# Smaller transfers between convolution groups, and an opening layernorm with five blocks turned ahead

## The chip, the core and the metric

One core of a Trainium2 chip runs the kernel. The time is device microseconds of one execution; for the kernel before it is the median of three runs. PE is TensorE, DVE is VectorE, ACT is ScalarE, POOL is GpSimd, and SP is SyncE, which issues almost all transfers.

## The reference

The input is four images of 128 channels and 64 x 64 pixels in float32. Cut to what matters:

```python
def conv_part(x):                       # x: layernorm over channels of the image
    qkv = conv1x1(x, w_qkv)             # 128 -> 384 channels
    agg = conv5x5(qkv, w_dw, groups=384)
    agg = conv1x1(agg, w_pw, groups=48) # 8 channels in, 8 out
    t = heads(concatenate([qkv, agg]))  # 32 heads of 8
    q, k, v = relu(t.q), relu(t.k), t.v
    kv = k.T @ [v, 1]                   # per head
    out = (q @ kv)[:, :-1] / ((q @ kv)[:, -1:] + 1e-15)
    return conv1x1(out, w_proj) * scale + bn_beta

x = x + conv_part(layernorm_c(x))
t = tokens(x)
t = t + top2_of_16_experts(layernorm_t(t))
```

## The kernel before, in words

Five programs, one for each engine, run side by side and wait for each other's semaphores by hand. The order on each engine is written out; nothing reorders it.

**Opening.** SP loads image 0 as one transfer (`load_image`, L313). The weights of q, k, v (`w_qkv`), the 5x5 taps (`w_dw`) and the grouped 1x1 (`w_pw`) are first reordered in DRAM (L318 to L324) and then loaded (L326 to L328). `pw_turned` is the 1x1 weights turned element by element. Eight setup loads count on one semaphore. The layernorm of image 0 runs in eight blocks of 512 tokens. For each block PE turns channels to tokens (`ln_turn`, L643), DVE makes the statistics (`ln_stats`, L691) and factors (`ln_factors`, L701), ACT the square root (`ln_deviation`, L675) and the normalised values into the single buffer `tok` (`ln_norm`, L679), PE turns them back (`ln_back`, L655), and ACT and DVE in turn copy them into `xn` (`ln_out`, L663). PE keeps two blocks ahead, in two banks of PSUM (L809 to L814). DVE then makes the taps (L1318), POOL spreads them to windows (L578), and SP stores the windows (L350).

**First halves.** `first_half_pe(b)` (L849) makes q, k and v of image b in 24 products (L857), which ACT and DVE evacuate alternately (L1119, L1346), and then runs attention over its own 16 heads: a key-value loop (L734), numerators (L750), turning back and projection (L768). The layernorm of image b+1 runs along with the numerators (`ahead`). SP stores q, k and v of the image as three transfers (`store_conv_in`, L339).

**Convolution.** There are 48 groups of channels for each image, 192 in all. One group is four products (L844), with operands in a ring of four buffers (`band` from `windows`, L368; `patch` from `conv_in`, L369). For each group `serve` (L377) waits for PE's last product of group g, loads group g + 4, waits for the evacuation and stores the result to `conv_out` (L386). PE runs one group at a time among its other work (`convolve`): the groups of image b are made during the attention over image b+1 and later, 32 groups for each half.

**Second halves.** `second_half_pe(b)` (L876) runs attention over the aggregated heads. SP loads k, v and q of them as three transfers (`load_agg`, L372) into the space of q, k and v. Layernorm, gate logits and routing of the tokens run along, and POOL scatters token rows.

After that come the experts (L944 to L1002) and the sum over each token's two experts.

The order of SP's queue around the change, before:

```python
next_image(0); store_conv_in(0, range(3))        # after the windows
next_image(1)                                    # waits for the layernorm of image 1
for g in range(RING): load_group(g)
for b in range(1, B):
    first = (b - 1) * PER_STAGE
    if b > 1 and b + 1 < B: next_image(b)        # loads all of image b + 1
    early = 6 if b == B - 1 else 16
    serve(first, first + early)
    for j in range(3):
        store_conv_in(b, (j,)); serve(first + early + j, first + early + j + 1)
```

Of the kernel before, what the change touches and what calls it, by code (L numbers as in the profile page):

```python
# [40 lines left out]
STEP_OF_QKV = 4  # L41
PER_STAGE = 32
# [13 lines left out]
def build(nc, x, w_qkv, w_dw, w_pw, w_proj, bn_gamma, bn_beta, gate_w, gate_b, w1, w2, w3, out):  # L56
# [6 lines left out]
    w_order = nc.dram_tensor("w_order", [3, C, C], F32, kind="Internal").ap()  # L63
    dw_order = nc.dram_tensor("dw_order", [3, C, KS * KS], F32, kind="Internal").ap()
    pw_turned = nc.dram_tensor("pw_turned", [DIM, 3 * C], F32, kind="Internal").ap()
    pw_order = nc.dram_tensor("pw_order", [3, C, DIM], F32, kind="Internal").ap()
    windows = nc.dram_tensor("windows", [3 * C, PT, TW * BW * 2], F32, kind="Internal").ap()

    with ExitStack() as ctx:
# [142 lines left out]
        w_rows = w_qkv.rearrange("(h j d) c a b -> j h (d c a b)", h=HEADS, j=3)  # L212
        dw_rows = w_dw.rearrange("(h j d) a y x -> j h (d a y x)", h=HEADS, j=3)
# [98 lines left out]
        def _(sp):  # L312
            def load_image(b):  # L313
                sp.dma_start(xin, x_chan[:, bass.ds(b, 1)].rearrange("c a h w -> c (a h w)")).then_inc(sm("x_in"), 16)

            load_image(0)

            sp.dma_start(pw_turned, w_pw.rearrange("n i a b -> i (n a b)"), allow_slow_non_contiguous=True)\  # L318
                .then_inc(sm("pw_turned"), 16)
            sp.dma_start(w_order.rearrange("j (h d) c -> j h (d c)", h=HEADS), w_rows).then_inc(sm("ordered"), 16)  # L320
            sp.dma_start(dw_order.rearrange("j (h d) t -> j h (d t)", h=HEADS), dw_rows).then_inc(sm("ordered"), 16)
            sp.wait_ge(sm("pw_turned"), 16)
            for j in range(3):
                sp.dma_start(pw_order[j].rearrange("(h i) o -> h i o", h=HEADS), pw_rows[j]).then_inc(sm("ordered"), 16)  # L324
            sp.wait_ge(sm("ordered"), 16 * 5)
            sp.dma_start(dw, dw_order.rearrange("j c t -> c j t")).then_inc(sm("setup_in"), 16)  # L326
            sp.dma_start(pw, pw_order.rearrange("j c o -> c j o")).then_inc(sm("setup_in"), 16)
            sp.dma_start(wrow, w_order.rearrange("j o c -> o j c")).then_inc(sm("setup_in"), 16)  # L328
# [3 lines left out]

            sp.dma_start(gw[:, :], gate_w).then_inc(sm("setup_in"), 16)
            sp.dma_start(gb[:, :], gate_b.rearrange("(a e) -> a e", a=1).broadcast_to([128, E])).then_inc(sm("setup_in"), 16)
# [4 lines left out]
            def store_conv_in(b, kinds):  # L339
# [3 lines left out]
                for j in kinds:  # L343
                    sp.dma_start(conv_in[kind_rows(j), :, bass.ds(b * OG, OG)], qkv[:, j])\
                        .then_inc(sm("conv_in_stored"), 16)
# [6 lines left out]
            def next_image(b):  # L352

                sp.wait_ge(sm("ln_turned"), b * NB + NB)
                sp.wait_ge(sm("x1_filled"), b * NPOS + NPOS)
                load_image(b + 1)

            next_image(0)
            store_conv_in(0, range(3))
# [12 lines left out]
            def load_agg(b, kinds):  # L372
                for j in kinds:
                    sp.dma_start(agg[:, j], conv_out[kind_rows(j), :, bass.ds(b * AG, AG)])\
                        .then_inc(sm("agg_kv_in" if j else "agg_q_in"), 16)
# [17 lines left out]
            next_image(1)  # L393
            sp.wait_ge(sm("band_stored"), 16 * 3)
            sp.wait_ge(sm("conv_in_stored"), 16 * 3 * 2)
            for g in range(RING):
                load_group(g)
            for b in range(1, B):
                first = (b - 1) * PER_STAGE
                if b > 1 and b + 1 < B:  # L400
                    next_image(b)
                early = 6 if b == B - 1 else 16
                serve(first, first + early)
# [3 lines left out]
                serve(first + early + 3, first + (PER_STAGE if b < B - 1 else 18))  # L407

# [3 lines left out]
            sp.wait_ge(sm("conv_in_stored"), 16 * 3 * (B + 1))  # L412
            all_stored(GROUPS)
            load_agg(0, (1,))
            serve(at, at + 2)
            load_agg(0, (2,))
            serve(at + 2, at + 6)
            load_agg(0, (0,))
            serve(at + 6, (B - 1) * PER_STAGE)

            for b in range(B - 1):
# [6 lines left out]
                load_agg(b + 1, (1,))  # L428
                serve(mid, mid + 2)
                load_agg(b + 1, (2,))  # L430
                late = max(first + 26, all_made)
                serve(mid + 2, late)
                pause(sp, sm("num_done1"), (b + 1) * UNITS)
                all_stored(all_made)
                load_agg(b + 1, (0,))
                if b < B - 2:
                    serve(late, first + PER_STAGE + 2)

# [80 lines left out]
        def _(pool):  # L519
# [36 lines left out]
            pool.sem_inc(sm("conv_in_stored"), 16 * 3)  # L556
# [6 lines left out]
            def fill(b):  # L563
                pool.wait_ge(sm("x_in"), b * 16 + 16)
# [78 lines left out]
        def ln_turn(pe, c, n):  # L643
            if n == 0:
                pe.wait_ge(sm("x_in"), c * 16 + 16)
            if ln_bank(c, 0) == ln_bank(c, 1):
                if n:
                    pe.wait_ge(sm("ln_normed"), c * NB + n)
            else:
                after(pe, "ln_normed", c * NB + n - 1)  # L650
# [4 lines left out]
        def ln_back(pe, c, n):  # L655
            pe.wait_ge(sm("ln_normed"), c * NB + n + 1)

            after(pe, "ln_out_dve" if n % 2 else "ln_out_act", c * (NB // 2) + (n + 1) // 2)
            for q in range(4):
                last = nc.tensor.transpose(ps[:, ln_back_bank(c), q * 128:(q + 1) * 128], tok[:, q], ident[:])  # L660
            last.then_inc(sm("ln_back"), 1)

        def ln_out(eng, copy, c, n):  # L663

            eng.wait_ge(sm("ln_back"), c * NB + n + 1)
            rows = ps[:, ln_back_bank(c), :].rearrange("p (k r q d e) -> p r d e k q", k=4, r=2, d=2, e=2)
# [46 lines left out]
        def attention_pe(pe, half, b, convolve, between=None, ahead=None, along=None):  # L713
# [59 lines left out]
            else:  # L773
                pe.wait_ge(sm("agg_q_in"), b * 16 + 16)
# [32 lines left out]
        def _(pe):  # L807
            pe.wait_ge(sm("ln_const"), 2)
            for n in range(2):  # L809
                ln_turn(pe, 0, n)  # L810
            for n in range(NB):
                ln_back(pe, 0, n)
                if n + 2 < NB:
                    ln_turn(pe, 0, n + 2)  # L814
# [3 lines left out]
            for j in range(3):  # L818
                nc.tensor.transpose(ps[:, 7, 128 * j:128 * j + 128], wrow[:, j], ident[:]).then_inc(sm("w_turned"), 1)
            for s in range(2):  # L820
                nc.tensor.transpose(ps[:, 6, 128 * s:128 * s + 128], wprow[:, s], ident[:]).then_inc(sm("w_turned"), 1)
# [54 lines left out]
            def second_half_pe(b, earlier, convolve):  # L876
                pe.wait_ge(sm("agg_kv_in"), b * 32 + 32)
# [204 lines left out]
        def _(act):  # L1082
# [12 lines left out]
            nc.scalar.copy(wqkv_t[:, :, :], ps[:, 7, 0:384].rearrange("p (j c) -> p j c", j=3)).then_inc(sm("w_ready"), 1)  # L1095
# [17 lines left out]
            def first_half_act(b, ahead, evacuate):  # L1113

                act.wait_ge(sm("conv_in_stored"), b * 48 + 48)
# [527 lines left out]
```

## Time and profile before

| | us |
|---|---|
| runs of the kernel before | 1583.13, 1589.35, 1587.46 |
| their median | 1587.46 |
| the profiled execution's own time | 1577.32 |
| its span, first to last instruction | 1575.4 |
| PE busy | 1304.8 (83%) |
| DVE busy | 673.7 (43%) |
| ACT busy | 602.4 (38%) |
| POOL busy | 594.9 (38%) |
| transfers of SP's queue | 46.9% of 16 DMA engines |

Busy time is the time in which an engine has an instruction under way. It is an average over stages with different limits: the opening, three first halves with convolution, four second halves, the experts (from 1035 us on) and the last sums. All rows below are of the profiled execution.

### The profile page before, as it was taken

How to read it: one execution, taken by the hardware profiler on the slowest of the kernel's cores; microseconds unless marked ns; L12 is line 12 of the kernel's file. 1: busy time of each engine (PE TensorE's matmuls, PEld its weight loads, DVE VectorE, ACT ScalarE, POOL GpSimd, SP SyncE). 2: the span in 40 equal slices, each digit the busy share in tenths (PEclk: the TensorE clock that was granted, in tenths of full speed). 3: DMA queues.
4: the chain of work that ended last, by engine and by line, in shares of the span. 5: the costliest groups of instructions: out<-in, count | busy, mean ns of one | idle time of the engine just before them, and what ended most of it. 6: DMA issues, size and time to landing. Idle time of an engine off the chain costs nothing.

```text
span 1575.4 us, 29560 instructions
## 1 busy us (share of the span) xinstructions
PE 1304.8 (83%) x8185; PEld 1114.2 (71%) x8186; DVE 673.7 (43%) x1944; ACT 602.4 (38%) x1343; POOL 594.9 (38%) x660
## 2 busy tenths in 40 slices
PE   2787988897897998998999877278888889999844
PEld 2374877586676787886787765177877789999832
DVE  3464235223531314436436366633333334444466
ACT  2354324232432222433433435154554446666400
POOL 3522000200000000003754767757777776666600
PEclk9998999998999999999999989589999999999955
DMA  6553396449448957658768634333322233322299
GB/s 60 203 181 123 124 261 191 139 153 276 128 150 263 327 163 260 194 166 266 230 186 260 206 103 154 103 82 107 92 85 84 84 92 89 87 84 81 62 314 326
DMA packets 222324, 257.59 MB, mean 164 GB/s; under 512 B 28569, under 2 KB 186959, under 8 KB 220830
## 3 DMA queue, kind: packets, MB, share of 16 engines
q1 hardware_dynamic: 205342, 222.67, 46.9%
q0 software_dynamic: 16896, 33.86, 6.3%
q8 instruction: 43, 0.70, 0.2%
q14 instruction: 43, 0.35, 0.1%
HBM read 154.12 MB, written 103.61 MB: 164 GB/s over the span
## 4 chain that ended last, share of the span: by engine, by line
PE 63%; DMA 9%; DVE 8%; issue 7%; SPq 5%; POOL 4%; ACT 4%; POOLq 0%; DVEq 0%; ACTq 0%
PE ps L844 19%; PE ps L964 10%; PE ps L857 6%; PE ps L974 4%; PE ps L734 4%; DMA arena<-conv_in 4%; PE ps L750 4%; PE ps L768 3%; POOL expert_out L610 2%; SPq L368 2%; DMA arena<-expert_out 2%; PE ps L720 2%; PE ps L724 2%; DMA expert_out<-arena 2%; PE ps L903 2%
## 5 line engine op out<-in xcount | busy, mean ns | idle before, releaser
L597 POOL DMA_INDIRECT rows_dram<-arena x256 | 250.7, 979 | 559.6 <-DVE arena L1471 474.0
L844 PE MATMUL ps<-arena 128*128 128x256 f32 x1536 | 394.8, 392 | 48.7 <-DMA arena<-conv_in 44.0
L844 PEld LDWEIGHTS ps<-arena 128*128 128x128 f32 x1536 | 290.6, 201 | 100.6 <-DMA arena<-conv_in 50.1
L610 POOL DMA_INDIRECT expert_out<-arena x272 | 268.1, 985 | 116.1 <-issue 90.0
L964 PE MATMUL ps<-arena 128*128 128x128 f32 x2176 | 268.9, 277 | 0.0
L964 PEld LDWEIGHTS ps<-arena 128*128 128x128 f32 x2176 | 255.5, 193 | 1.6 <-issue 0.7
L1560 DVE TENSOR_TENSOR arena<-arena,ps 128x512 f32<-128x512 f32 x136 | 93.5, 688 | 243.3 <-ACT arena L1187 231.3
L1192 ACT COPY arena<-arena 128x512 f32 x272 | 168.2, 618 | 59.8 <-DVE arena L1547 27.0
L1187 ACT ACTIVATE arena<-ps 128x512 f32<-128x512 f32 x136 | 81.2, 597 | 177.1 <-PE ps L964 177.1
L974 PE MATMUL ps<-arena 128*128 x1088 | 144.0, 275 | 0.4 <-issue 0.4
L974 PEld LDWEIGHTS ps<-arena 128*128 128x128 f32 x1088 | 132.3, 192 | 0.6 <-issue 0.6
L570 POOL TENSOR_TENSOR x<-arena,cols 128x256 f32<-128x256 f32 x64 | 44.5, 742 | 227.2 <-DMA arena<-in_x_dram 196.7
L750 PEld LDWEIGHTS ps<-arena 128*128 128x128 f32 x512 | 81.8, 202 | 42.6 <-DVE arena L1254 25.9
L750 PE MATMUL ps<-arena 128*128 128x144 f32 x512 | 91.1, 306 | 23.6 <-DVE arena L1254 19.4
L1048 ACT ACTIVATE arena<-ps,cols 128x32 f32<-128x32 f32 x128 | 37.5, 293 | 169.1 <-PE ps L750 168.6
L857 PE MATMUL ps<-arena,wqkv_t 128*128 128x512 f32 x192 | 95.9, 651 | 3.4 <-issue 2.7
L949 PE MATMUL ps<-ident,arena 128*128 128x128 f32 x272 | 55.9, 288 | 51.0 <-DMA arena<-rows_dram 42.9
L1111 ACT ACTIVATE arena<-ps 128x256 f32<-128x256 f32 x96 | 37.2, 388 | 157.8 <-PE ps L844 157.8
L1339 DVE TENSOR_SCALAR arena<-ps 128x256 f32<-128x256 f32 x64 | 27.1, 424 | 134.2 <-PE ps L844 134.1
L768 PE MATMUL ps<-arena,wproj_t 128*128 128x512 f32 x128 | 70.0, 629 | 12.9 <-ACT arena L1055 12.6
L949 PEld LDWEIGHTS ps<-ident,arena 128*128 128x128 f32 x272 | 31.2, 143 | 63.7 <-issue 33.1
L734 PEld LDWEIGHTS ps<-arena 128*128 128x128 f32 x552 | 71.4, 191 | 5.6 <-issue 3.2
(162 smaller groups left out, 1616.1 us busy)
## 6 DMA issues: line engine op xcount, KB each, us to landing
arena<-windows SPq DMA_DIRECT2D x192, 256.0 KB, 3.2
conv_in<-arena SPq DMA_DIRECT2D x12, 2312.0 KB, 13.8
arena<-conv_in SPq DMA_DIRECT2D x192, 144.5 KB, 3.2
conv_out<-arena SPq DMA_DIRECT2D x192, 128.0 KB, 2.9
arena<-conv_out SPq DMA_DIRECT2D x12, 2048.0 KB, 9.7
arena<-rows_dram SPq DMA_DIRECT2D x272, 65.0 KB
arena<-expert_out SPq DMA_DIRECT2D x32, 512.0 KB, 5.3
arena<-in_x_dram SPq DMA_DIRECT2D x4, 2048.0 KB, 8.5
```

The source lines that it names most:

```text
L597: nc.gpsimd.indirect_dma_start(rows_dram[:, :], bass.IndirectOffsetOnAxis(ap=slot[:, b % 2, k, t:t + 1], axis=0), tokrows[:, b % 2, t], No ...
L610: nc.gpsimd.indirect_dma_start(expert_out[:, :], bass.IndirectOffsetOnAxis(ap=xrow[:, u, k, C:C + 1].bitcast(I32), axis=0), yr[:, u % YRIN ...
L734: last = nc.tensor.matmul(ps[:, 6, 0:130], kt[:, n % 2, q], vt[:, n % 2, q, 0:130], start=(n == 0 and q == 0), stop=(n == nk - 1 and q == ...
L750: last = nc.tensor.matmul(num_rows(half, b, m)[:, q], query(2 * m + q), bd, start=True, stop=True)
L768: nc.tensor.matmul(ps[:, proj_bank(half, b, n), :], wproj_t[:, half], oc[:, n % 2], start=True, stop=True)\
L844: product = nc.tensor.matmul(ps[:, g % 2, 0:AG], band[:, u, dy * PT * BW * 2 + dx:(dy + 1) * PT * BW * 2:2], grid[:, dy:dy + GA, dx:dx + G ...
L857: nc.tensor.matmul(ps[:, 2 + n % 4, :], wqkv_t[:, j], xn[:, 2 * two:2 * two + 2], start=True, stop=True)\
L949: last = nc.tensor.transpose(ps[:, 7 - 3 * (u % 2), k * 128:(k + 1) * 128], xrow[:, u, k, 0:C], ident[:])
L964: last = nc.tensor.matmul(ps[:, 2 * (u % 2) + n // 2, at_col:at_col + 128], w_up[:, u % 2, k, n * 128:(n + 1) * 128], xt[:, u % 2, k], sta ...
L974: last = nc.tensor.matmul(ps[:, 6 - u % 2, k * C:(k + 1) * C], hid[:, u % HRING, n * 256 + k * 128:n * 256 + (k + 1) * 128], w_all[:, 2 * ...
L1192: last = nc.scalar.copy(w_up[:, u % 2, k], w_all[:, bass.ds(at_w, 2 * HID)])
L1560: nc.vector.tensor_tensor(hid[:, u % HRING], gs[:, u % 2], ps[:, 2 * (u % 2) + 1, :], ALU.mult)\
```

## The change

Image 0 comes in four parts, each on a semaphore of its own. PE turns five blocks ahead, in six banks, and the turned-back blocks use two banks. The weights of q, k, v and the taps are loaded straight from their tensors, the three reorderings in DRAM but `pw_turned` are gone, and the taps' eight loads have their own semaphore (`taps_in`); DVE evacuates the projection's weights ahead of the taps. The next images come in four parts with three conv groups between, q, k and v are stored in halves with one group between, and aggregated values are loaded in halves with two or more groups between. The windows are stored after q, k and v of image 0, and the first four groups are loaded without the wait for image 1.

```diff
+X_IN = 16 * PT
-        SETUP_LOADS = 8
+        SETUP_LOADS = 6
+        TAP_LOADS = 8
         def ln_bank(c, n):
-            return 4 if c > 1 else 4 + 3 * (n % 2)
-        def ln_back_bank(c):
-            return 7 if c > 1 else 0
+            return n % 6 if c == 0 else 4 + 3 * (n % 2) if c == 1 else 4
+        def ln_back_bank(c, n):
+            return 6 + n % 2 if c == 0 else 7 if c > 1 else 0
...
-            load_image(0)
-            sp.dma_start(pw_turned, w_pw.rearrange("n i a b -> i (n a b)"), allow_slow_non_contiguous=True)\
-                .then_inc(sm("pw_turned"), 16)
-            sp.dma_start(w_order.rearrange("j (h d) c -> j h (d c)", h=HEADS), w_rows).then_inc(sm("ordered"), 16)
-            sp.dma_start(dw_order.rearrange("j (h d) t -> j h (d t)", h=HEADS), dw_rows).then_inc(sm("ordered"), 16)
-            sp.wait_ge(sm("pw_turned"), 16)
...
+            for i in range(PT):
+                part = slice(i * PT * GA * PT * PT, (i + 1) * PT * GA * PT * PT)
+                sp.dma_start(xin[:, part], x_chan[:, 0:1].rearrange("c a h w -> c (a h w)")[:, part]).then_inc(sm(f"x_first{i}"), 16)
             for j in range(3):
+                sp.dma_start(wrow[:, j], w_rows[j]).then_inc(sm("setup_in"), 16)
...
+            sp.dma_start(pw_turned, w_pw.rearrange("n i a b -> i (n a b)"), allow_slow_non_contiguous=True)\
+                .then_inc(sm("pw_turned"), 16)
+            for j in range(3):
+                sp.dma_start(dw[:, j], dw_rows[j]).then_inc(sm("taps_in"), 16)
...
+            sp.wait_ge(sm("pw_turned"), 16)
+            for j in range(3):
+                sp.dma_start(pw[:, j], pw_rows[j]).then_inc(sm("taps_in"), 16)
...
+            def store_conv_in(b, j, i):
+                half = slice(i * NPOS // 2, (i + 1) * NPOS // 2)
                 sp.wait_ge(sm("qkv_act"), (b + 1) * (QKV // 2))
                 sp.wait_ge(sm("qkv_dve"), (b + 1) * (QKV // 2))
+                sp.dma_start(conv_in[kind_rows(j), half, b * OG:(b + 1) * OG], qkv[:, j, half])\
+                    .then_inc(sm("conv_in_stored"), 16)
...
+            def load_between(b, j, first, past):
+                mid = (first + past) // 2
+                load_agg(b, j, 0)
+                serve(first, mid)
+                load_agg(b, j, 1)
+                serve(mid, past)
...
-            next_image(1)
             sp.wait_ge(sm("band_stored"), 16 * 3)
...
+                if b + 1 < B:
+                    next_image(b)
+                    for i in range(PT):
+                        load_image(b + 1, i)
+                        serve(first + 3 * i, first + 3 * i + 3)
+                    serve(first + 12, first + early)
...
                 for j in range(3):
-                    store_conv_in(b, (j,))
-                    serve(first + early + j, first + early + j + 1)
+                    for i in range(2):
+                        store_conv_in(b, j, i)
+                        serve(first + early + 2 * j + i, first + early + 2 * j + i + 1)
...
-            load_agg(0, (1,))
-            serve(at, at + 2)
-            load_agg(0, (2,))
-            serve(at + 2, at + 6)
-            load_agg(0, (0,))
-            serve(at + 6, (B - 1) * PER_STAGE)
+            load_between(0, 1, at, at + 4)
+            load_between(0, 2, at + 4, at + 8)
+            load_between(0, 0, at + 8, (B - 1) * PER_STAGE)
...
         def ln_turn(pe, c, n):
+            if c == 0 and n % 2 == 0:
+                pe.wait_ge(sm(f"x_first{n // 2}"), 16)
+            if c and n == 0:
+                pe.wait_ge(sm("x_in"), c * X_IN)
+            ring = 6 if c == 0 else 2 if c == 1 else 1
+            if n >= ring:
+                pe.wait_ge(sm("ln_normed"), c * NB + n + 1 - ring)
...
-            for n in range(2):
+            for n in range(5):
                 ln_turn(pe, 0, n)
             for n in range(NB):
                 ln_back(pe, 0, n)
-                if n + 2 < NB:
-                    ln_turn(pe, 0, n + 2)
+                if n + 5 < NB:
+                    ln_turn(pe, 0, n + 5)
...
+            dve.wait_ge(sm("w_turned"), 5)
+            nc.vector.tensor_copy(wproj_t[:, :, :], ps[:, 5, 0:256].rearrange("p (s c) -> p s c", s=2))\
+                .then_inc(sm("w_ready"), 1)
             dve.wait_ge(sm("taps_ready"), 1)
+            dve.wait_ge(sm("taps_in"), 16 * TAP_LOADS)
```

The later images' aggregated values (`load_agg(b + 1, ...)`) are split in the same way: k at group `mid`, v at `mid + 4`, q at `late`. POOL's `fill(0)`, which adds the bias to image 0, now waits for the four parts.

## Rows read from the trace of the kernel before

**Rows 1.** The page's chain of work that ended last, shares by line

```profile
PE ps L844 19%; PE ps L964 10%; PE ps L857 6%; PE ps L974 4%; PE ps L734 4%; DMA arena<-conv_in 4%; PE ps L750 4%; PE ps L768 3%; POOL expert_out L610 2%; SPq L368 2%; DMA arena<-expert_out 2%; PE ps L720 2%; PE ps L724 2%; DMA expert_out<-arena 2%; PE ps L903 2%
```

**Rows 2.** Waits of PE, whole run: total us, times, longest

```profile
PE ps L844 <- DMA arena<-conv_in: 44.0, 14, 5.8
...
PE ps L652 <- DMA arena<-in_x_dram: 8.8, 1, 8.8
```

**Rows 3.** Waits of PE in 208.9 to 283.5, 460 to 560, 560 to 925 us

```profile
PE ps L844 <- DMA arena<-conv_in: 10.0, 2, 5.7
...
PE ps L844 <- DMA arena<-conv_in: 10.3, 4, 4.9
...
PE ps L844 <- DMA arena<-conv_in: 13.7, 6, 3.7
```

**Rows 4.** Timeline of SP's queue, image 1: start, us in issue, line

```profile
209.85 0.55 SPq L344 DMA_DIRECT2D conv_in<-arena  x1
...
225.54 6.36 SPq L368 DMA_DIRECT2D arena<-windows  x1
```

**Rows 5.** The page's DMA issues: KB each, median us from issue to landing

```profile
arena<-windows SPq DMA_DIRECT2D x192, 256.0 KB, 3.2
conv_in<-arena SPq DMA_DIRECT2D x12, 2312.0 KB, 13.8
arena<-conv_in SPq DMA_DIRECT2D x192, 144.5 KB, 3.2
conv_out<-arena SPq DMA_DIRECT2D x192, 128.0 KB, 2.9
...
arena<-expert_out SPq DMA_DIRECT2D x32, 512.0 KB, 5.3
```

**Rows 6.** Windows: length, busy us of engines, granted clock, DMA share, GB/s

```profile
78.50:98.00 19.50, 18.02 (x156) 17.47 (x156) 7.75 (x15) 11.10 (x28) 11.21 (x16) 1.00 0.99 321
208.90:283.50 74.60, 60.29 (x305) 49.69 (x305) 34.55 (x144) 27.28 (x88) 0.00 (x0) 0.90 0.81 239
209.80:242.00 32.20, 22.21 (x111) 18.23 (x109) 13.43 (x55) 9.61 (x29) 0.00 (x0) 0.87 1.08 297
229.20:236.00 6.80, 4.43 (x12) 3.71 (x13) 0.00 (x0) 0.56 (x2) 0.00 (x0) 0.58 1.09 315
478.20:493.00 14.80, 7.45 (x49) 6.62 (x49) 2.41 (x4) 2.58 (x7) 0.00 (x0) 1.00 1.07 336
```

**Rows 7.** Timeline of the opening: start, us, engine, line, idle before

```profile
13.50 1.51 ACT L683 ACTIVATE arena<-ps,arena 128x128 f32<-128x128 f32 x4 [0.25 <-DVE arena L706]
...
42.63 1.12 PE L660 MATMUL ps<-ident,arena 128*128 128x128 f32 x4 [3.31 <-ACT arena L683]
43.54 1.06 PE L652 MATMUL ps<-ident,arena 128*128 128x128 f32 x4
44.64 0.89 DVE L694 BATCH_NORM_STATS2 arena<-ps 128x6 f32<-128x128 f32 x4 [2.81 <-PE ps L652]
46.16 0.16 DVE L706 SCALAR_TENSOR_TENSOR arena<-arena 128x4 f32<-128x4 f32 x1
46.30 0.75 ACT L672 COPY arena<-ps 128x128 f32<-128x128 f32 x4
46.92 1.54 ACT L683 ACTIVATE arena<-ps,arena 128x128 f32<-128x128 f32 x4
49.73 1.50 ACT L683 ACTIVATE arena<-ps,arena 128x128 f32<-128x128 f32 x4 [1.27 <-PE ps L660]
51.16 2.51 DVE L1318 TENSOR_TENSOR arena<-arena 128x200 f32<-128x200 f32 x3
54.09 1.22 PE L857 MATMUL ps<-arena,wqkv_t 128*128 128x512 f32 x1 [0.62 <-ACT wqkv_t L1095]
```

**Rows 8.** Timeline of SP's queue at the opening

```profile
1.25 0.89 SPq L318 DMA_DIRECT2D pw_turned<-in_L_conv_w_pw_dram  x1
...
36.49 1.88 SPq L324 DMA_DIRECT2D pw_order<-pw_turned  x3
```

More of the change, by code:

```diff
@@ L370, in load_group, with load_agg @@
                     .then_inc(sm(f"group_in{u}"), 16)
[L372 to L375, printed above, removed]
+            def load_agg(b, j, i):
+                half = slice(i * NPOS // 2, (i + 1) * NPOS // 2)
+                sp.dma_start(agg[:, j, half], conv_out[kind_rows(j), half, b * AG:(b + 1) * AG])\
+                    .then_inc(sm("agg_kv_in" if j else "agg_q_in"), 16)
+            def load_between(b, j, first, past):
[4 more added lines that the diff above has]
+                serve(mid, past)
             def serve(first, past):
@@ L399, in _ @@
                 first = (b - 1) * PER_STAGE
-                if b > 1 and b + 1 < B:
+                early = 6 if b == B - 1 else 16
+                if b + 1 < B:
                     next_image(b)
-                early = 6 if b == B - 1 else 16
-                serve(first, first + early)
+                    for i in range(PT):
+                        load_image(b + 1, i)
+                        serve(first + 3 * i, first + 3 * i + 3)
+                    serve(first + 12, first + early)
+                else:
+                    serve(first, first + early)
                 for j in range(3):
-                    store_conv_in(b, (j,))
-                    serve(first + early + j, first + early + j + 1)
-                serve(first + early + 3, first + (PER_STAGE if b < B - 1 else 18))
+                    for i in range(2):
+                        store_conv_in(b, j, i)
+                        serve(first + early + 2 * j + i, first + early + 2 * j + i + 1)
+                serve(first + early + 6, first + (PER_STAGE if b < B - 1 else 18))
             at = (B - 2) * PER_STAGE + 18
@@ L563, in fill @@
             def fill(b):
-                pool.wait_ge(sm("x_in"), b * 16 + 16)
+                if b:
+                    pool.wait_ge(sm("x_in"), b * X_IN)
+                else:
+                    for i in range(PT):
+                        pool.wait_ge(sm(f"x_first{i}"), 16)
                 for pos in range(NPOS):
@@ L656, in ln_back @@
             pe.wait_ge(sm("ln_normed"), c * NB + n + 1)
-            after(pe, "ln_out_dve" if n % 2 else "ln_out_act", c * (NB // 2) + (n + 1) // 2)
+            if c == 0:
+                after(pe, "ln_out_act" if n % 2 else "ln_out_dve", n // 2)
+            else:
+                pe.wait_ge(sm("ln_out_dve" if n % 2 else "ln_out_act"), c * (NB // 2) + (n + 1) // 2)
             for q in range(4):
-                last = nc.tensor.transpose(ps[:, ln_back_bank(c), q * 128:(q + 1) * 128], tok[:, q], ident[:])
+                last = nc.tensor.transpose(ps[:, ln_back_bank(c, n), q * 128:(q + 1) * 128], tok[:, q], ident[:])
             last.then_inc(sm("ln_back"), 1)
@@ L1094, in _ @@
             act.wait_ge(sm("w_turned"), 5)
-            nc.scalar.copy(wqkv_t[:, :, :], ps[:, 7, 0:384].rearrange("p (j c) -> p j c", j=3)).then_inc(sm("w_ready"), 1)
+            nc.scalar.copy(wqkv_t[:, :, :], ps[:, 4, 0:384].rearrange("p (j c) -> p j c", j=3)).then_inc(sm("w_ready"), 1)
             at_group = [0]
```

83 lines of the change are left out of this document (33 added, 50 removed).

## The prediction

> **What bounds the kernel now.** I read the chain of waits first. Most of what ended last is TensorE (PE), and its largest line is L844, the grouped convolution [rows 1], so the question is what PE waits for. The waits of PE answer it: the convolution's operand loads, 44.0 us in 14 waits, are its longest wait of all, and the first image costs it 8.8 us before the first instruction [rows 2]. By stretch these 44 us are 10.0 us in image 1's numerators (image 2's stretch gives 9.9, row not shown), 10.3 us around image 3's stores and the first loads of aggregated values (2.8 of them there), and 13.7 us in the later loads of aggregated values [rows 3]; that is all 44. The queue of SP tells why: in image 1 the three stores of q, k and v are issued from 209.85 us on, one conv group served between two of them, and a 256 KB operand load then sits 6.36 us in its issue behind the third [rows 4]. One store is 2312 KB [rows 5]. The link is full meanwhile: 297 GB/s at a busy share of 1.08 over 209.8 to 242.0 us, against 321 GB/s where only stores run. After a stall the granted clock is 0.58 over 229.2 to 236.0 us, so most of that stretch is at 1.2 and not 2.4 GHz [rows 6].
>
> The other place is the opening: PE is idle most of the first 54 us, while the layernorm of image 0 goes round a loop of four engines [rows 7].
>
> **A. The layernorm of image 0.** Today block n+2 is turned only after block n is normalised, and VectorE (DVE) puts the statistics of n+2 ahead of the factors of n+1. So one step is: turn back (42.63), turn of the next block (43.54), statistics (44.64), factors (46.16), on every second block a copy out of 0.75 on ScalarE (ACT), normalise (46.92) [rows 7]. From the first normalise at 13.50 to the eighth at 49.73 that is 36.2 us for seven steps. With five blocks turned ahead, statistics no longer wait for PE. What stays is the single buffer `tok`: normalise, turn back, normalise. The last step shows it with no turn in it: 46.92 to 49.73, 2.81 us. Three of the seven steps also carry the 0.75 us copy. 7 x 2.81 + 3 x 0.75 = 21.9 us, a gain of 14.3. DVE's own work per block (0.89 statistics, some 0.4 aggregates, 0.35 factors, 0.88 copy every second block) is some 2.1 us, under that.
>
> The start also moves. Image 0 lands whole just before 8.8 us now [rows 2]; of four parts of 512 KB the first is enough for the first two turns. No row shows such a load on an idle queue. A 128 KB transfer lands 2.9 us after issue and a 512 KB one, among others, 5.3 [rows 5]. I take 4.2, nearer the second because the size is the same; issued at 0.8 it is there at 5.0, and the gain is 8.8 - 5.0 = 3.8 us (bounds 2.7 to 5.1). The later parts are there before PE's fifth turn needs the third. So the QKV of image 0 could start 18 us earlier, at 36 and not 54.09 us.
>
> Not all of it stays, because of an added wait: DVE waits for the taps' loads, and behind it are the three multiplies of 2.51 us [rows 7] and all its QKV evacuations, which PE needs from its sixth product on. POOL's window copies follow the multiplies, with room until ACT's attention. The taps need `pw_turned`, whose wait ended at 36.49 us though it was issued at 1.25 [rows 8]. It will sit behind four parts of x and six weight loads, issued near 5.7 (ten issues of some 0.5 us). If it takes as long from its issue, it ends at 40.9; if its time runs from the end of x (8.8 to 36.5, 27.7 us), x and the weights end near 10 and it ends near 38; if the reordering of `w_qkv` beside it, gone now, held it up, it may end near 30, an estimate. I take 38, since x stands ahead of it in the queue as before. The three `pw` loads then issue (1.88 us [rows 8]) and land (some 2 us): 41.7. Multiplies end at 44.2, the first copy at 44.9; PE wanted it at 36 + 6.8 = 42.8. That loses 2 us, or 3 with a slow restart. **A gains 15 us** (bounds 7 and 18.5). The first 60 us of attention over image 0 hold no convolution, so this shift passes whole to image 1.
>
> **B. Stores of images 1 and 2.** One step of the queue is today a store and one group's traffic (256 + 144.5 + 128 KB): 2.91 MB, 9.8 us at 297 GB/s. PE wants a group every 3.8 us: the stretch from 208.9 to 283.5 us holds 16 groups [rows 6], and its 74.6 us less 10.0 of stalls less 4.3 lost at the low clock (half of PE's 4.43 busy us in 229.2 to 236.0 and of as much after the second stall) make 60.3. Three steps fall 3 x 6.0 = 18 us behind; the stalls were 10, so four buffers cover 8. Afterwards six steps of 1.73 MB, 5.8 us each, fall 6 x 2.0 = 12 us behind: 4 us are left uncovered. PE's early groups go faster than 3.8 us, so I take 5 in pieces under 3 us. Such a piece cost no clock: the stretch from 478.2 to 493.0 us, with a stall of 2.46 us in it, was granted 1.00 [rows 6]. 14.3 - 5 - 1 for what I don't see: **8 us each, 16** (bounds 3 and 14 each; a loss is excluded, since the bytes are the same and a group's load has less ahead of it).
>
> **C. Image 3.** The same, in the key-value loop at 3.5 us a group: stalls of 7.5 us (10.3 less 2.8) and 1.3 of clock; the lag falls from 18.9 to 13.8 us, so some 5 to 7 come back. **6 us** (3 to 8.7).
>
> **D. Aggregated values.** Loads of 2 MB become halves with two groups between. The stalls there are the 13.7 us of [rows 3] and the 2.8 before them, with 4.7 of clock worked out as in B: 21 us. A half is 3.5 us of link at 300 GB/s, two groups 3.6; PE takes 6 to 7 us for two groups, so nothing piles up. I take 18 (bounds 10 and 21), since the last half is issued four groups later than now; PE needs it ten groups after that.
>
> **Edits at nothing.** Parts of x for images 2 and 3: 512 KB every third group, in QKV and key-value loops, where none of the 44 us of stalls lies; if that cover is gone, each costs 1.8 us at 297 GB/s. Windows stored after q, k, v of image 0: the group loads they hold up are due some 20 us later. Group loads ahead of the wait for image 1's layernorm: no stall was there. 37 more transfers on SP (12 stores, 12 of aggregated values, 12 of x, one of setup) at some 0.55 us of issue each: SP waits for PE most of the time; uncovered, 20 us.
>
> The sum is 15 + 16 + 6 + 18 = 55 us. Against the profiled execution, 1577.32 us (a span of 1575.4 and 1.9 around it), that is 1522. This execution is 10 us under the median of the runs, so I forecast 1587.5 - 55 = **1533 us**.
>
> A rule speaks against the change. Landing times grow far slower than the bytes (128 KB in 2.9 us, 256 KB in 3.2) and the stores' stretch with its small loads keeps 297 of 321 GB/s [rows 5, 6], which speaks for transfers that overlap. The Trainium skill, DMA: Bandwidth & Descriptors (Bandwidth; Anatomy of one DMA), asks for at least 1 MiB a transfer and puts a fixed cost of about 2.0 us on each; the parts of x are half of that size. By that figure, an estimate, 37 more transfers would cost up to 74 us if nothing covered them, and the kernel would end some 20 us later than before; by the rows they cost nothing. No run here shows yet which; the third rival prices it from rows.
>
> **The rivals.**
> - *The link stays the bound.* The bytes are the same and the link is already full at 297 GB/s; stalls come back as many small ones, with the low clock. For it: share 1.08 in the stores' stretch. Against: in the rest of the stage the link has room (239 GB/s over it), so it is order and not volume. A 15, B 4, C 2, D 8: 29 us, **1558**.
> - *The taps come late.* If `pw_turned` ends at 50, DVE resumes near 57 and PE loses 14 of A's 18: 4 + 40, **1543**.
> - *Slower: transfers that don't overlap.* Place: SP's queue among the conv groups. A 128 KB store needs 2.9 us, 2.5 beyond its bytes at 321 GB/s; if each added transfer pays that in front of a group load and the stalls stay, 9 of the 37 eat A and the measurable bound besides ((15 + 7.9) / 2.5). With 18 exposed: +45 - 15, **1617**. Against: the long issue of 6.36 us shows a full queue, not a drained one.
> - *It doesn't do what it says.* Another engine holds the loop of image 0, and the halves reach the link back to back, since SP issues them while PE is stalled: under 8 us, **1583**. Against: 2.81 us in the last step.
>
> **Numbers.** My forecast with its parts has 0.64, the full link 0.17, late taps 0.11, no effect 0.05, slower 0.03. About 0.5%, 7.9 us, is what a measurement can tell from no change. The first three are all faster: 0.92. All terms at their upper bounds give 77 us, 1510; at their lower 26, 1562; the first two rivals lie inside. 1510 to 1562 leaves out the last two and the corners.
>
> **What would show it.** In the profile after: the first turn near 5 us; normalise steps of about 3.1 us; QKV of image 0 from 36 us, with a DVE wait for the taps that ends near 42; waits of L844 for its loads at 10 to 15 us in total instead of 44.0, none above 3 us; no granted clock near 0.58 there; the stretch of image 1's numerators some 66 us instead of 74.6. I am wrong if the first normalise steps stay near 5 us, if `pw_turned` ends past 45, or if the waits of L844 stay above 25 us.

## The result and the profile after

The changed kernel takes 1528.19 us (median of four runs, 1524.11 to 1529.82) against 1587.49 us for the kernel before, measured beside it: a ratio of 0.9618, interval 0.9591 to 0.9645. The forecast was 1533. The profiled execution took 1524.11 us with a span of 1522.2, so 53.2 us less span than the one read before the change; the sum of the prediction was 55.

The page after, beside [rows 1, 5]: the chain's shares by line, then DMA issues (KB each, median us from issue to landing). L868 is the convolution, L881 the products of q, k and v.

```profile
PE ps L868 19%; PE ps L988 9%; PE ps L881 6%; PE ps L998 4%; DMA arena<-conv_in 4%; PE ps L758 4%; POOL expert_out L631 3%; PE ps L774 3%; PE ps L792 3%; DMA pw_turned<-in_L_conv_w_pw_dram 2%; DMA arena<-expert_out 2%; PE ps L744 2%; POOL rows_dram L618 2%; PE ps L748 2%; PE ps L927 2%
...
conv_in<-arena SPq DMA_DIRECT2D x24, 1156.0 KB, 10.0
...
arena<-conv_out SPq DMA_DIRECT2D x24, 1024.0 KB, 7.7
...
arena<-in_x_dram SPq DMA_DIRECT2D x16, 512.0 KB, 4.9
```

The chain is still PE's. Halving a store takes its landing from 13.8 to 10.0 us. One name is new: `pw_turned`, 2% of the chain. The waits of PE after (total us, times, longest) answer to [rows 2]:

```profile
PE ps L868 <- DMA arena<-conv_in: 21.5, 12, 2.9
...
PE ps L684 <- ACT arena L707: 13.2, 8, 2.3
...
PE ps L673 <- DMA arena<-in_x_dram: 4.9, 1, 4.9
...
PE ps L881 <- DVE arena L1371: 3.8, 1, 3.8
```

The convolution waits 21.5 us where it waited 44.0, for the first part of image 0 4.9 us instead of 8.8, and the added wait for the taps shows as 3.8 us. The timeline after (start, us, engine, line, idle before), the opening and then image 1's stores, answers to [rows 4, 7, 8]:

```profile
4.90 4.10 PE L673 MATMUL ps<-ident,arena 128*128 128x128 f32 x20 [4.90 <-DMA arena<-in_x_dram]
7.11 15.00 SPq L328 DMA_DIRECT2D arena<-in_L_conv_w_dw_dram  x3
9.56 1.50 ACT L707 ACTIVATE arena<-ps,arena 128x128 f32<-128x128 f32 x4 [0.26 <-DVE arena L730]
30.35 1.50 ACT L707 ACTIVATE arena<-ps,arena 128x128 f32<-128x128 f32 x4 [1.27 <-PE ps L684]
34.72 6.76 PE L881 MATMUL ps<-arena,wqkv_t 128*128 128x512 f32 x10 [0.62 <-ACT wqkv_t L1119]
39.62 1.83 SPq L333 DMA_DIRECT2D arena<-pw_turned  x3
43.69 0.92 DVE L1346 TENSOR_TENSOR arena<-arena 128x200 f32<-128x200 f32 x3 [9.13 <-DMA arena<-pw_turned]
45.27 18.27 PE L881 MATMUL ps<-arena,wqkv_t 128*128 128x512 f32 x38 [3.79 <-DVE arena L1371]
...
213.27 0.54 SPq L343 DMA_DIRECT2D conv_in<-arena  x1
213.86 3.90 SPq L374 DMA_DIRECT2D arena<-windows  x1
215.89 1.37 PE L868 MATMUL ps<-arena 128*128 128x256 f32 x4 [2.78 <-DMA arena<-conv_in]
219.12 0.55 SPq L343 DMA_DIRECT2D conv_in<-arena  x1
219.71 3.97 SPq L374 DMA_DIRECT2D arena<-windows  x1
227.32 2.08 PE L868 MATMUL ps<-arena 128*128 128x256 f32 x4 [2.86 <-DMA arena<-conv_in]
```

The eight normalise instructions run from 9.56 to 30.35: 20.8 us for seven steps, 2.97 each. QKV of image 0 starts at 34.72 instead of 54.09, stops after ten products, and resumes at 45.27 when DVE is past the taps. In image 1 a group's load still sits 3.9 us in its issue behind each of the last two half stores, and PE stands for 2.78 and 2.86 us. The windows after (columns as in [rows 6]):

```profile
192.60:261.40 68.80, 58.18 (x304) 47.70 (x305) 34.55 (x144) 27.38 (x88) 0.00 (x0) 0.95 0.89 247
217.00:227.00 10.00, 7.46 (x35) 6.00 (x33) 4.67 (x20) 3.79 (x13) 0.00 (x0) 0.84 1.09 300
227.30:230.50 3.20, 3.18 (x10) 2.80 (x11) 0.00 (x0) 0.11 (x1) 0.00 (x0) 0.53 1.08 234
261.40:398.40 137.00, 123.17 (x629) 97.46 (x629) 52.85 (x176) 47.27 (x134) 11.19 (x16) 0.98 0.67 191
363.90:367.00 3.10, 3.06 (x9) 2.71 (x10) 0.00 (x0) 0.00 (x0) 0.00 (x0) 0.52 1.10 222
461.80:465.00 3.20, 3.17 (x9) 2.57 (x10) 0.00 (x0) 0.00 (x0) 0.00 (x0) 0.60 1.10 246
519.96:857.80 337.84, 320.82 (x1881) 278.80 (x1881) 146.52 (x499) 125.99 (x318) 109.27 (x123) 0.99 0.71 223
612.00:619.00 7.00, 6.86 (x27) 6.04 (x28) 1.94 (x12) 1.50 (x5) 0.00 (x0) 0.54 0.58 197
```

Image 1's numerators last 68.8 us instead of 74.6. After three of the pieces of stall that are left (2.86 us before 227.32, 2.82 before 363.9, 1.94 before 461.8) the granted clock is 0.52 to 0.60: that is 1.2 GHz for most of these stretches. Not every piece costs clock: after 2.06 us before 351.3, 2.69 before 357.7 and a second 1.94 before 467.5 it is 1.00.

Starts of the stages, each the first instruction of its line in the timeline of PE (us; the last column is the experiment with the stores in quarters):

| stage starts | before | after | gained in the stage before it | stores in quarters |
|---|---|---|---|---|
| QKV of image 1 | 140.43 | 125.02 | 15.4 | 122.05 |
| QKV of image 2 | 283.49 | 261.42 | 6.7 | 248.73 |
| QKV of image 3 | 426.55 | 398.36 | 6.1 | 374.76 |
| second half of image 0 | 557.37 | 519.96 | 9.2 | 493.97 |
| second half of image 3 | 911.09 | 857.80 | 15.9 | 827.35 |

From there on the two profiles keep their distance, 53.3 us: experts and sums are as they were. Each column is one profile, and stages whose code is the same differ by some us between profiles (below).

### The profile page after: what moved, and what is told of

It is laid out like the page before. It is cut to its first block, busy times and chain, and to the rows that moved or that the text cites. A ratio compares the mean times of both kernels' runs of the same rounds, so it can differ in the third digit from the quotient of the medians.

```text
span 1522.2 us, 29612 instructions
## 1 busy us (share of the span) xinstructions
PE 1285.7 (84%) x8185; PEld 1100.2 (72%) x8186; DVE 672.7 (44%) x1944; ACT 602.6 (40%) x1343; POOL 594.7 (39%) x660
## 4 chain that ended last, share of the span: by engine, by line
PE 60%; DMA 11%; issue 8%; DVE 7%; POOL 6%; SPq 3%; ACT 3%; POOLq 0%; DVEq 0%; ACTq 0%
PE ps L868 19%; PE ps L988 9%; PE ps L881 6%; PE ps L998 4%; DMA arena<-conv_in 4%; PE ps L758 4%; POOL expert_out L631 3%; PE ps L774 3%; PE ps L792 3%; DMA pw_turned<-in_L_conv_w_pw_dram 2%; DMA arena<-expert_out 2%; PE ps L744 2%; POOL rows_dram L618 2%; PE ps L748 2%; PE ps L927 2%
## 5 line engine op out<-in xcount | busy, mean ns | idle before, releaser
L868 PE MATMUL ps<-arena 128*128 128x256 f32 x1536 | 387.5, 386 | 26.6 <-DMA arena<-conv_in 21.5
L868 PEld LDWEIGHTS ps<-arena 128*128 128x128 f32 x1536 | 286.1, 198 | 77.8 <-DMA arena<-conv_in 30.6
L881 PE MATMUL ps<-arena,wqkv_t 128*128 128x512 f32 x192 | 92.9, 633 | 7.1 <-DVE arena L1371 3.8
```

The lines of the kernel that those rows point to most:

```text
L868: product = nc.tensor.matmul(ps[:, g % 2, 0:AG], band[:, u, dy * PT * BW * 2 + dx:(dy + 1) * PT * BW * 2:2], grid[:, dy:dy + GA, dx:dx + G ...
L881: nc.tensor.matmul(ps[:, 2 + n % 4, :], wqkv_t[:, j], xn[:, 2 * two:2 * two + 2], start=True, stop=True)\
```

## The experiments

Each edit is made to the changed kernel. The first four ran beside the kernel before at 1586.3 us, the next four at 1587.82, the last four on a chip where the kernel before took 1576.19; so ratios are compared across sets, and times and stages within one. "Waits" are PE's waits of the convolution for its loads in the profile (21.5 us in the changed kernel).

**The opening alone.** Stores, aggregated values and images go whole, as before:

```diff
-                for i in range(2): store_conv_in(b, j, i); serve(...)
+                store_conv_in(b, j); serve(first + early + j, first + early + j + 1)
-            load_between(0, 1, at, at + 4)
+            load_agg(0, 1); serve(at, at + 2)
-                    for i in range(PT): load_image(b + 1, i); serve(...)
+                    load_image(b + 1); serve(first, first + early)
```

> Only the opening is changed (image 0 in four parts, five blocks turned ahead, weights loaded straight, windows stored after q, k and v); the later images, the stores of q, k, v and the aggregated values go whole, as in the kernel before. Theory of the sum (every part pays by itself): QKV of image 1 starts near 125 us as in the changed kernel, against 140.4 before; 15 us are gained against the kernel before, some 1572, and the waits of the convolution for its loads stay near 44 us. Rival (the opening's gain is taken back later, by loads that now meet the stores): the waits for loads grow beyond 50 us, and under 8 us are gained.

Measured: 1566.68 us, ratio 0.9874 (0.9828 to 0.9920), waits 53.2 us in 17 pieces, the longest 7.5. By the medians the opening keeps 19.6 us. In the profiles image 1 begins at 123.80, 16.6 us earlier, and the spans end 10.8 us apart; but the profiled execution of the kernel before was 10 us under its median. The rival is half right: waits do grow, by 9, and images 1, 2 and 3 take 145.1, 145.8 and 134.2 us instead of 143.1, 143.1 and 130.8. Most of A passes to the end; how much, between 10.8 and 19.6 us, these runs don't settle.

**Stores whole, all else changed.** The first pair of lines above.

> The changed kernel with q, k and v stored whole again, one group between. Theory (a store ahead of a group's load is what PE waits for): image 1 and 2 are each 6.5 us longer, image 3 some 6, the whole 19 us slower than the changed kernel, near 1547, with waits for loads near 44 - 14 - 5 = 38 us in total less what the halves of aggregated values save, so 27 to 35. Rival (the link is the bound, halves only spread the stalls): under 6 us slower.

Measured: 1549.07, ratio 0.9761 (0.9721 to 0.9802), 20.9 us slower than the changed kernel. The waits are 39.4 us in all, more than the 27 to 35 expected. From 125 to 500 us and from 500 to 900:

```profile
PE ps L865 <- DMA arena<-conv_in: 35.6, 7, 7.4
...
PE ps L865 <- DMA arena<-conv_in: 3.7, 3, 1.7
```

All of it lies in the stages with stores: image 1 takes 145.3 us (136.4 changed), image 2 146.0 (136.9), image 3 128.9 (121.6), and the second halves stay as they are.

**Aggregated values whole, all else changed.** The second pair of lines.

> The changed kernel with the aggregated values loaded whole again, where the kernel before loaded them. Theory: the 13.7 us of stalls of its second halves, the 2.8 us before them and the low clock after come back: 17 to 19 us slower than the changed kernel, near 1546. Rival (these stalls came from the stores of the first halves and from lag carried on): under 6 us slower.

Measured: 1548.48, ratio 0.9765 (0.9721 to 0.9809), 20.3 us slower. The same two stretches:

```profile
PE ps L861 <- DMA arena<-conv_in: 21.9, 9, 3.7
...
PE ps L861 <- DMA arena<-conv_in: 18.6, 8, 4.2
```

Here the second stretch grows, from 2.9 to 18.6 us. Image 2 stays as it is (137.2 us); image 1, whose code is the same, takes 139.1 (136.4); and image 3, which has the first of these loads, 128.8 (121.6). The edit undoes the size and the spacing of these loads together; which of the two counts here was not tried. Terms B with C, and D, act apart from each other: 19.6 + 20.9 + 20.3 is 60.8 against 59.3 measured for all together.

**Images whole, all else changed.** The third pair of lines.

> The changed kernel with images 1 to 3 loaded whole again. Theory (these loads lie where the link has room): within 3 us of the changed kernel, 1525 to 1531. Rival (a load of 2 MB ahead of a group's load stalls PE as a store does, 7 us for each of two images less three buffers of slack): 4 to 10 us slower, with new waits for loads between 125 and 160 us and between 261 and 295 us.

Measured: 1527.76, ratio 0.9613 (0.9564 to 0.9662), waits 22.4: no difference that can be told. Parts of the next x are an edit at nothing.

**Two blocks ahead instead of five**, the banks unchanged:

```diff
-            for n in range(5):
+            for n in range(2):
-                if n + 5 < NB: ln_turn(pe, 0, n + 5)
+                if n + 2 < NB: ln_turn(pe, 0, n + 2)
```

> The changed kernel with PE only two blocks ahead in the opening, everything else kept. Theory (turning ahead takes PE out of the loop, and the taps' wait takes back part of it): normalise steps return from 2.97 to about 5.2 us, QKV of image 0 starts some 15 us later, near 50 us, but the taps are there by then, so it runs in 24 and not 29 us: 10 us slower than the changed kernel, near 1538. Rival (image 0 in parts is what helped, the depth does nothing): under 3 us slower, steps near 3 us.

Measured: 1539.48, ratio 0.9697 (0.9654 to 0.9739), 11.3 us slower. Seven normalise steps take 36.6 us, 5.2 each, as expected and as in the kernel before. QKV of image 0 starts at 50.75, 16 us later, but takes 23.1 us instead of 28.8 since the taps are ready by then. So turning ahead is worth 16 us at the QKV and 11 at the end, because the taps were in the way.

**The turned weights written with 384 channels outermost**:

```diff
-sp.dma_start(pw_turned, w_pw.rearrange("n i a b -> i (n a b)"), ...)
+sp.dma_start(pw_turned.rearrange("i n -> n i"), w_pw.rearrange("n i a b -> n (i a b)"), ...)
```

> The changed kernel with the element-by-element turn of the 1x1 weights written with the 384 channels outermost and not the 8 inputs; the same 3072 elements, the same place in the queue. Theory (with 8 outermost only part of the DMA engines carry it): its wait ends near 25 us and not at 39.6, the taps are ready before QKV of image 0, which runs in 24 and not 28.8 us, 5 us faster than the changed kernel, near 1523. Rival (elements come at a fixed rate whatever the shape): the wait ends at 38 to 41 us, within 2 us.

Measured: 1523.24, ratio 0.9585 (0.9542 to 0.9628). SP's queue at the opening:

```profile
6.37 0.59 SPq L325 DMA_DIRECT2D pw_turned<-in_L_conv_w_pw_dram  x1
7.00 4.69 SPq L328 DMA_DIRECT2D arena<-in_L_conv_w_dw_dram  x3
...
18.85 2.54 SPq L333 DMA_DIRECT2D arena<-pw_turned  x3
```

The wait for `pw_turned` ends at 18.85 instead of 39.62, and the three tap loads behind it sit 4.69 us in their issue instead of 15.00. The Trainium skill, DMA: Bandwidth & Descriptors (Rules for kernel authors), says that the slowest dimension of the two access patterns sets how many of the 16 engines a transfer is spread over, and that an outer dimension under 16 confines it; here it was 8. The trace agrees in its direction, 20.8 us earlier, but does not show this as the cause. In the windows from 12 to 18 and from 18 to 24 us the busy share of the 16 DMA engines is 0.92 and 1.10 in the changed kernel, with 0 and 2 GB/s moved, and 0.23 and 0.28 here. That speaks for elements that each take longer rather than for engines left idle, and what makes them slow stays open. QKV of image 0 then takes 23.7 us and image 1 starts 4.1 us earlier than in the changed kernel.

**The taps' multiplies behind DVE's fifth evacuation**, which takes DVE's wait for the taps away from PE's path (`make_taps` holds the wait and the three multiplies):

```diff
                     nc.vector.tensor_copy(qkv_place(n), qkv_made(n)).then_inc(sm("qkv_dve"), 1)
+                    if b == 0 and n == 9:
+                        make_taps()
```

> The changed kernel with DVE's wait for the taps and their three multiplies moved behind its fifth QKV evacuation of image 0. Theory (the 5.2 us by which QKV of image 0 is longer than before, 28.8 against 23.6, are DVE's wait for the taps): QKV of image 0 ends near 58.5 us, all that follows is 5 us earlier, near 1523. Rival (QKV of image 0 is longer because of the low clock or because POOL and the transfers disturb it): it still takes 27 us or more, within 2 us of the changed kernel.

Measured: 1519.86, ratio 0.9589 (0.9534 to 0.9643). QKV of image 0 takes 22.4 us and image 1 starts 4.9 us earlier. So both ways round take the taps out of PE's path. How much that is worth in the median is not shown: the intervals of both overlap that of the changed kernel, and the loss is not the same in each execution. With the opening untouched, PE waited 3.8 us for DVE's first copy in the changed kernel, 1.9 in the next experiment, and not at all in two kernels on the last chip, where `pw_turned`'s wait ended at 35.8; image 1 started at 120.24 to 125.02 us in the eight profiles with this opening.

**Stores in quarters**, one group behind each:

```diff
-                half = slice(i * NPOS // 2, (i + 1) * NPOS // 2)
+                half = slice(i * NPOS // 4, (i + 1) * NPOS // 4)
-                    for i in range(2):
-                        store_conv_in(b, j, i); serve(first + early + 2 * j + i, ... + 1)
+                    for i in range(4):
+                        store_conv_in(b, j, i); serve(first + early + 4 * j + i, ... + 1)
```

> The changed kernel with q, k and v stored in quarters, still one group between two of them. Theory (a group's load waits for the bytes ahead of it in the queue): a step is 0.59 MB of store and 0.54 MB of a group, 3.8 us at 297 GB/s, as PE's pace, so waits for loads fall from 21.5 us to under 8 and the low clock goes with them: 10 us faster than the changed kernel, some 1518. Rival (each transfer has a cost of its own that is not covered, some 2 us): 36 transfers more, waits for loads grow, and it is 5 to 30 us slower.

Measured: **1495.26**, ratio 0.9429 (0.9383 to 0.9475): 33 us below the changed kernel. The theory had the sign and a third of the size, the rival the wrong sign (the quarters add 24 transfers, not the 36 it counted). In the profiles the difference is 30.7 us: 23.0 in images 1 to 3, where the edit acts, and 3.0 in the opening and 4.5 in the second halves, whose code is the same. SP's queue in image 1, one step:

```profile
210.28 0.54 SPq L343 DMA_DIRECT2D conv_in<-arena  x1
210.85 0.60 SPq L374 DMA_DIRECT2D arena<-windows  x1
211.50 1.11 SPq L375 DMA_DIRECT2D arena<-conv_in  x1
212.66 0.93 SPq L400 DMA_DIRECT2D conv_out<-arena  x1
213.69 0.54 SPq L343 DMA_DIRECT2D conv_in<-arena  x1
```

No issue among the stores of image 1 takes over 1.5 us, and this step takes 3.4 us, about what PE wants. The waits of PE over the run, and the windows of image 2's stage and of the second halves:

```profile
PE ps L868 <- DMA arena<-conv_in: 3.6, 4, 1.2
```

```profile
248.70:374.80 126.10, 120.78 (x629) 96.44 (x629) 52.79 (x176) 47.00 (x134) 11.13 (x16) 0.99 0.67 207
...
493.97:827.35 333.38, 317.57 (x1881) 276.15 (x1881) 146.07 (x499) 125.82 (x318) 108.93 (x123) 1.00 0.72 226
```

Image 2 shows where the gain is from: its waits were 8.5 us in the changed kernel and are none, and PE's busy time for the same 629 products falls from 123.17 to 120.78. That is 8.5 + 2.4 = 10.9 us, the whole difference of the stage (136.9 to 126.0). The part in PE's busy time, where the low clock shows, is a fifth of it.

**What in the quarters does it.** Two kernels take spread and size apart: halves with two groups behind each, and quarters in pairs, back to back, with one group behind the pair.

```diff
+                        serve(first + early + 4 * j + 2 * i, first + early + 4 * j + 2 * i + 2)      # halves, spread
...
+                        store_conv_in(b, j, 2 * i)                                                   # quarters, close
+                        store_conv_in(b, j, 2 * i + 1)
                         serve(first + early + 2 * j + i, first + early + 2 * j + i + 1)
```

> Stores stay in halves, with two groups behind each where the changed kernel has one. Theory (what PE still waited for is the lag of the queue per group: a half and one group are 1.73 MB, 5.8 us against 3.8 us a group; a half and two groups are 2.26 MB, 7.6 us against 7.6): nearly all that the quarters gave, 1495 to 1503, waits of the convolution for its loads 3 to 9 us. Rival (the size of the transfer that stands ahead of a group's load decides: 1156 KB ahead of each second load): 1510 to 1520, waits 12 to 18 us.

> Stores in quarters, but two quarters back to back and one group behind the pair, so the bytes between groups are those of the changed kernel. Theory (order and bytes between groups decide): 1525 to 1531 as the changed kernel, waits of the convolution 19 to 24 us. Rival 1 (smaller transfers help by themselves): below 1515. Rival 2 (each of the 24 added transfers, 18 of them among groups, pays 2.5 us that nothing hides): 1528 + 45 = 1573, or a part of that, above 1540.

Halves spread: 1496.86, ratio 0.9507 (0.9470 to 0.9545). Quarters close: 1517.44, ratio 0.9617 (0.9588 to 0.9647), beside 0.9618 for the changed kernel. PE's waits, of the one and then of the other:

```profile
PE ps L868 <- DMA arena<-conv_in: 3.9, 6, 1.2
```

```profile
PE ps L869 <- DMA arena<-conv_in: 17.6, 12, 3.0
```

On one chip, beside the same runs of before, the two stand 20.6 us apart. (Quarters close came in under the 1525 to 1531 us and the 19 to 24 us of waits expected; the kernel before takes 11 us less on that chip.) It is the bytes of stores per group that decide, not the size of one transfer: with the same spread, halves do about as well as quarters (128 us for images 1 and 2 each, 126 to 127 with quarters), though a whole half stands ahead of each second group's load; and with the same bytes per group twice as many transfers leave the ratio as it was. The Trainium skill, DMA: Bandwidth & Descriptors (Bandwidth), asks for at least 1 MiB a transfer; the quarters of 578 KB are under that, and here the runs show no price for it: in pairs, with the halves' bytes per group, they leave the ratio at 0.9617, and spread out they move 291 GB/s over image 1's numerators, against 247 with halves, since the numerators take less time.

**All three repairs together** (the weights with 384 outermost, the taps later, the stores in quarters), and then the aggregated values in quarters as well:

> Stores in quarters, the taps' multiplies behind the fifth evacuation of VectorE, and the turned weights written with 384 channels outermost, all three. Theory (each removes a wait in another place; the last two remove the same one, TensorE's wait for VectorE in the QKV of image 0): 1495.3 - 5 = 1490 us; QKV of image 0 in 22 to 23 us, waits of the convolution for its loads below 5 us. Rival (with the opening shorter, image 1 comes before its loads do, and gives it back as waits): 1495, waits above 7 us.

> As the first of this set, and the aggregated values loaded in quarters too, one group behind each. Theory: what is left of waits in the second halves (2.9 us in the changed kernel, with as much again of low clock) goes: 3 us below the first of this set, 1487. Rival (the last quarter comes later than the last half did, and TensorE waits for it): the second halves 2 to 6 us longer.

Measured: 1498.73, ratio 0.9514 (0.9480 to 0.9548), and 1493.31, ratio 0.9466 (0.9431 to 0.9501). Neither can be told from the spread halves beside them; the first of the two met neither its theory (1490) nor its rival (waits above 7 us; they are 3.9). By ratio the stores in quarters alone are the lowest of all, on another chip, but their interval overlaps that of the last. On this chip the opening had nothing left to repair: image 1 starts at 120.84 with the two repairs and at 120.24 without. With aggregated values in quarters the view of PE's waits has no wait for the convolution's loads left, yet the second halves up to image 3's last 335.9 us, 1.8 longer than in the kernel without them (334.1). Image 0's is 0.8 us shorter and image 1's 2.5 longer, and PE's timeline and windows show what stands in the latter:

```profile
691.63 1.12 PE L790 MATMUL ps<-arena,wproj_t 128*128 128x512 f32 x2 [1.12 <-ACT arena L1077]
693.53 0.97 PE L909 MATMUL ps<-ident,x 128*128 128x128 f32 x4 [0.78 <-DVE x L1281]
694.30 1.91 PE L866 MATMUL ps<-arena 128*128 128x256 f32 x4
```

```profile
694.00:697.00 3.00, 3.00 (x13) 2.62 (x11) 1.27 (x8) 0.00 (x0) 2.39 (x3) 0.50 0.70 244
```

After two waits of 1.12 and 0.78 us at the end of a half, neither for a load, the clock falls to 0.50, the lower level; in the kernel without them the same two waits stand around 695 us and the clock stays at 1.00. The rival's number nearly came true (1.8 for 2 to 6 us), by another cause than the rival's.

## Why the prediction was near, and where it failed

- **A, 15 us: 15.4, with misses that offset each other.** First turn 4.90 (predicted 5.0), steps 2.97 (3.1), QKV of image 0 at 34.72 (36). The loss to the taps is larger than the 2 to 3 us put down: QKV takes 28.8 us where it took 23.6, 5.2 more, with a wait of 3.8 and a slow restart (38 products in 18.3 us, 16.6 with the stores in quarters). The wait for `pw_turned` ended at 39.62, not 38. The multiplies took 0.92 us and not 2.51, which gave 1.6 back. In the other seven profiles with this opening image 1 starts 16.5 to 20.2 us earlier than in the kernel before, so the agreement to 0.4 us is luck.
- **B, 8 us for each of images 1 and 2: 6.7 and 6.1.** This is the step that failed. Its rate held where the queue was full: a step of 5.8 us was worked out, and the last two half stores are issued 5.85 us apart (the four steps ahead of them took 4.0 to 6.0). But it left 5 us in short pieces and 1 for the rest. The waits are 6.2 us in image 1 and 8.5 in image 2, so the four buffers covered less than the 8 us that were read from the kernel before. And it took from the row of 478.2 to 493.0 us [rows 6] that pieces under 3 us cost no clock. That row tests one stall alone, of 2.46 us, as it ends 0.2 us behind the next, of 4.89. Some do and some don't, as these three in a row show; the granted clock is 1.00 behind the first two and 0.52 behind the third:

```profile
351.26 1.14 PE L868 MATMUL ps<-arena 128*128 128x256 f32 x4 [2.06 <-DMA arena<-conv_in]
357.75 1.14 PE L868 MATMUL ps<-arena 128*128 128x256 f32 x4 [2.69 <-DMA arena<-conv_in]
363.94 2.07 PE L868 MATMUL ps<-arena 128*128 128x256 f32 x4 [2.82 <-DMA arena<-conv_in]
```

What was left, as the quarters took it away, is 9.7 and 10.9 us: the waits, and 3.4 and 2.4 us of PE's busy time. The term came out only 1 to 2 us short by luck, because what stood to be gained was underrated too: image 2's stage went from 143.1 to 126.0 us in the end, 17, where 14.3 were counted.
- **C and the part of D in image 3, 6 + 2.8: 9.2.** **The rest of D, 15.2: 15.9.** Undoing the halves of aggregated values alone brought back 15.7 us of waits in the second halves, so the cause is shown too. The sizes agree better than one profile of each kernel can bear: with the same stores and loads in image 3, its stage took 122.5 to 126.9 us in four other profiles (121.6 in the changed kernel's), and with the same loads the second halves took 333.4 to 341.2 us (337.8).
- **Edits at nothing.** Images in parts: shown, by the kernel with whole images. The added transfers: shown for stores, by the close quarters. The windows stored later and the group loads ahead of image 1's layernorm were not tried by themselves.
- **The signs.** Longest wait under 3 us: held (2.9). Waits of 10 to 15 us: missed, 21.5. No granted clock near 0.58: missed. Numerators of image 1 near 66 us: 68.8.
- **The rivals.** The full link came true in its first half, small stalls with a low clock, but not as a bound: with the same bytes in another order the waits fall to 3.6 us. Late taps: 5.2 us of the 14. Transfers that don't overlap: refuted for stores, since 18 more of them among groups left the ratio at 0.9617. No effect: refuted, with steps of 2.97 us in the opening and stages 6 to 9 us shorter where stores are halved.

What stays open is how often the two short waits at the end of a half cost clock: such a drop stands in the changed kernel at 612 us (0.54 over 7 us; PE's busy time in the second halves is 320.8 us against 317.6 with the stores in quarters, which has the same two waits at 583 us and 1.00 after them). That is 3.3 us that differ between executions without a difference in the code there. Why the kernel before takes 11 us less on the last chip was not tried either.

## What to carry to other kernels

When small urgent loads share a queue with large transfers, count bytes per step of the consumer: large pieces and the step's own traffic, over the measured rate, against the time that the consumer takes for a step. Spread the large transfers until that fits; it is the spacing that pays, not the size of a piece. A stall that has been cut into short ones is not yet gone: look at the granted clock behind each. And a term that comes out right in one profile may do so by chance: read the same stage in several.

## What was not expected of the hardware

- The granted clock fell after some short waits and not after others as long: to 0.52 to 0.60 after 2.86, 2.82 and 1.94 us in the changed kernel, while 2.69, 2.06 and another 1.94 us left it at 1.00. After waits of 1.12 and 0.78 us it fell to 0.50 and 0.54 in two profiles and stayed at 1.00 in another. What tells them apart was not found.
- The three multiplies of the taps took 2.51 us while POOL added the bias to image 0 [rows 7], and 0.92 us when POOL stood idle. That POOL's work is the cause was not tested by itself.
- A transfer of element-wise turned weights held up loads of other tensors behind it in the queue: 15.00 us in issue for three of them, 4.69 with the channels outermost.
- The wait for the same turned weights ended at 35.78 to 39.62 us in eight profiles with the same opening.
